# Attention probabilities laid out in row halves, spread by 64-row matmuls

**Trace summary.** How to read it: one execution, slowest core, us unless ns; L and a number is a source line. 1 busy time by engine, 2 the same in 40 slices (tenths; PEclk the granted TensorE clock), 3 DMA queues, 4 the chain that set the end, 5 groups by cost and what they waited for, 6 DMA issues and landing times.

```text
span 1240.1 us, 19788 instructions
## 1 busy us (share of the span) xinstructions
PE 1198.8 (97%) x7428; PEld 1012.1 (82%) x7428; DVE 1028.3 (83%) x1750; ACT 593.5 (48%) x1054; POOL 505.2 (41%) x699
## 2 busy tenths in 40 slices
PE   4698999999999999999999999999999999999998
PEld 3367788787888878788887879888788887978897
DVE  6999888997979789797988979798897879888643
ACT  4234545444554554445454444645454454444443
POOL 7437345152633516363351635425163541506000
PEclk9799999999999999999999999999999999999999
DMA  6002222031222203122221322212132221202131
GB/s 226 1 18 86 69 70 86 19 119 52 86 86 68 87 19 120 51 87 71 67 87 33 104 68 87 68 60 79 52 103 69 83 72 41 98 35 97 59 110 62
DMA packets 34127, 91.64 MB, mean 74 GB/s; under 512 B 4720, under 2 KB 13296, under 8 KB 34032
## 3 DMA queue, kind: packets, MB, share of 16 engines
q1 hardware_dynamic: 30960, 81.99, 19.7%
q0 software_dynamic: 3072, 8.39, 2.2%
HBM read 81.46 MB, written 8.91 MB: 73 GB/s over the span
## 4 chain that ended last, share of the span: by engine, by line
PE 91%; DVE 6%; issue 1%; POOL 1%; ACT 1%; DMA 0%; POOLq 0%; DVEq 0%; SPq 0%
PE psY L1349 33%; PE psH L1334 32%; PE psB L1384 10%; PE psB L1400 4%; PE psA L1431 4%; PE psA L1419 2%; PE psB L1419 2%; DVE ring L293 1%; PE psA L1443 1%; PE psB L1368 1%; PE psA L1368 1%; DVE ring L873 1%; DVE w_lo L794 1%; PE psA L1457 1%; PE psA L1450 0%
## 5 line engine op out<-in xcount | busy, mean ns | idle before, releaser
L1349 PE MATMUL psY<-w_hi,hid_hi 128*128 128x256 f32 x1152 | 326.8, 284 | 1.0 <-DVE hid_lo L810 1.0
L1349 PE MATMUL psY<-w_hi,hid_lo 128*128 128x256 f32 x1152 | 324.3, 282 | 0.0
L1349 PE MATMUL psY<-w_lo,hid_hi 128*128 128x256 f32 x1152 | 324.0, 281 | 0.0
L557 ACT ACTIVATE p_sb<-r_sb 128x512 f32<-128x512 f32 x288 | 180.9, 628 | 263.8 <-DVE r_sb L804 218.8
L559 ACT ACTIVATE hid_hi<-r_sb 128x512 fp32r<-128x512 f32 x288 | 179.4, 623 | 207.7 <-PE psY L1349 205.1
L804 DVE SCALAR_TENSOR_TENSOR r_sb<-psH,cwB 128x512 f32<-128x512 f32 x256 | 173.1, 682 | 80.4 <-PE psH L1334 77.6
L1349 PEld LDWEIGHTS psY<-w_hi,hid_hi 128*128 128x128 f32 x1152 | 217.6, 189 | 21.7 <-DVE hid_lo L810 12.5
L1334 PE MATMUL psH<-xT_hi,w_hi 128*128 128x512 f32 x576 | 230.1, 399 | 0.5 <-ACT r_sb L552 0.5
L1334 PE MATMUL psH<-xT_hi,w_lo 128*128 128x512 f32 x576 | 227.5, 395 | 0.0
L1334 PE MATMUL psH<-xT_lo,w_hi 128*128 128x512 f32 x576 | 226.9, 394 | 0.0
L1349 PEld LDWEIGHTS psY<-w_lo,hid_hi 128*128 128x128 f32 x1152 | 217.4, 189 | 9.3
(11 more groups left out here) (152 smaller groups left out, 1847.5 us busy)
## 6 DMA issues: line engine op xcount, KB each, us to landing
cwB<-cw_dram SPq DMA_DIRECT2D x128, 512.0 KB, 3.7
out<-h SPq DMA_DIRECT2D x32, 256.0 KB, 3.2
xin<-table,idx POOLq DMA_INDIRECT x64, 3.3
ring<-w_t SPq DMA_DIRECT2D x4, 256.0 KB, 4.7
h<-w_t SPq DMA_DIRECT2D x2, 512.0 KB, 8.6
ring<-w_t SPq DMA_DIRECT2D x1, 512.0 KB, 4.8
p_sb<-w_t SPq DMA_DIRECT2D x2, 256.0 KB, 8.0
cwB<-w_t SPq DMA_DIRECT2D x1, 512.0 KB, 8.6
```

Of the source, the lines that this page charges most:

```text
L557: nc.scalar.activation(p_sb[:, n % 2, :], r_sb[:, n % 2, :], ACT.Square)
L1349: last = nc.tensor.matmul(psY[:, j // 2, (j % 2) * D:(j % 2 + 1) * D], hid[a][:, e % R, j * P:(j + 1) * P], W2[b][:, e, :], start=(e == 0 ...
```

**Starting point.**

| what | value |
|---|---|
| time, median of 3 runs | 1239.5 us (1238.7 to 1239.53) |
| profiled execution, span | 1240.1 us |
| PE busy | 1198.8 us (97%), 7428 matmuls |
| DVE busy | 1028.3 us (83%) |
| ACT busy | 593.5 us (48%) |
| chain that ended last | PE 91%, DVE 6%, issue 1%, POOL 1%, ACT 1% |
| spread matmuls (L1419) | 256, 2% of the chain on psA and 2% on psB |

**Reference program.**

```python
h = take(weight, x)                                    # x: (8, 1024) -> (8, 1024, 256)
q, k, v = split(layernorm(h) @ qkv_proj.T + qkv_bias)  # 16 heads of 16
attn = softmax(0.25 * einsum('bld,bmd->blm', q, k), -1)  # l, m: 8 positions
out = einsum('blm,bmd->bld', attn, v)
h = h + out @ out_proj.T + out_bias
h = h + experts(layernorm(h))      # relu(.)^2 experts, top 4 of 16, and a shared one
```

**Modification.** The two query positions of a pair move apart: li now selects rows 0 to 63 or 64 to 127, and within such a half the two head groups ih hold 32 rows each. The high and low halves of one head group and one li thus lie in the same 64 rows. A spread matmul contracts 64 rows: li = 0 the upper row half of the array, li = 1 the lower one. The high and the low half of the probabilities are each written by four instructions on 32 rows, where they were written by two on 64 rows. The spread matrix has half as many columns, and four GpSimd steps on it at the start each cover 32 rows of pattern. The order of the calls is the same on every engine.

```diff
-        spread = sb("spread", [P, L, P], f32r)
+        spread = sb("spread", [P, LP, P], f32r)
...
-                sp_f = rows(r_sb[:, :, :])
+                sp_f = rows(r_sb[:, :, :])[:, 0:LP * P]
...
-                v = sp_f.rearrange("p (a b h d) -> p a b h d", a=LP, b=2, h=HH)
-                for ih in range(KH):
-                    for b in range(2):
-                        link(nc.gpsimd.affine_select(out=v[:, :, b, :, :], in_=v[:, :, b, :, :],
-                                                     compare_op=ALU.not_equal, fill=1.0,
-                                                     base=-(64 * ih + 32 * b), channel_multiplier=1,
-                                                     pattern=[[-HH, LP], [-1, HH], [0, DH]]))
+                v = sp_f.rearrange("p (a h d) -> p a h d", a=LP, h=HH)
+                for quadrant in range(4):
+                    link(nc.gpsimd.affine_select(out=v, in_=v, compare_op=ALU.not_equal, fill=1.0,
+                                                 base=-32 * quadrant, channel_multiplier=1,
+                                                 pattern=[[-HH, LP], [-1, HH], [0, DH]]))
@@ probs_high, ScalarE
                 for ih in range(KH):
-                    rows = slice(64 * ih, 64 * ih + 64)
-                    last = nc.scalar.copy(pr[ih][rows, :], s_sb[rows, :, :].rearrange("p m n -> p (m n)"))
+                    for li in range(2):
+                        mine = slice(64 * li + 32 * ih, 64 * li + 32 * ih + 32)
+                        last = nc.scalar.copy(pr[ih][mine, :], s_sb[mine, :, :].rearrange("p m n -> p (m n)"))
@@ probs_low, VectorE
                 for ih in range(KH):
-                    rows = slice(64 * ih, 64 * ih + 64)
-                    last = nc.vector.tensor_tensor(pr[ih][64 - 64 * ih:128 - 64 * ih, :],
-                                                   s_sb[rows, :, :].rearrange("p m n -> p (m n)"),
-                                                   pr[ih][rows, :].bitcast(f32), ALU.subtract)
+                    for li in range(2):
+                        mine = slice(64 * li + 32 * ih, 64 * li + 32 * ih + 32)
+                        other = slice(64 * li + 32 - 32 * ih, 64 * li + 64 - 32 * ih)
+                        last = nc.vector.tensor_tensor(pr[ih][other, :],
+                                                       s_sb[mine, :, :].rearrange("p m n -> p (m n)"),
+                                                       pr[ih][mine, :].bitcast(f32), ALU.subtract)
@@ score, TensorE
-                        row = 64 * ih + 32 * li
+                        row = 64 * li + 32 * ih
@@ spread_probs, TensorE
                 for li in range(2):
-                    last = nc.tensor.matmul(ps[:, li, :], spread[:, 2 * lp + li, :], pr[ih][:, :],
+                    half = slice(64 * li, 64 * li + 64)
+                    last = nc.tensor.matmul(ps[:, li, :], spread[half, lp, :], pr[ih][half, :],
                                             start=True, stop=True)
```

More of the change, by code:

```diff
@@ L642, in spread_in @@
                 nc.scalar.copy(spread[:, :, :].rearrange("p a b -> p (a b)"),
-                               rows(r_sb[:, :, :])).then_inc(spread_ready, 1)
+                               rows(r_sb[:, :, :])[:, 0:LP * P]).then_inc(spread_ready, 1)
             def period(b):
```

**Effect.** Run time went up by 2.9%.

The change made the kernel slower: 1276.0 us (median of 4 runs, 1275.3 to 1277.9) against 1239.5 us, a ratio of 1.0294 with a 95% interval of 1.0282 to 1.0306. The span of the profiled execution went from 1240.1 to 1274.5 us, 34.4 us more. That is 2 us less than the medians show, because the profiled execution before was a long one: seven later timed runs of the same kernel had spans of 1235.5 to 1239.7 us.

The account below looks back on a forecast made before the run. TensorE, busy 97% of the span, was taken as the bound. Over 15 blocks +21 us of waiting, less 3 to 8 us gained, plus 2 to 3 us in the first block: +17 us, 1256 us, 8 in 10 within 1240 to 1275.

Parts of the forecast that it names:

- the latency of the split instructions: Ahead of a block's first spread matmuls: subtractions end 2.0 us later, holding TensorE some 1.4 us a block.
- the gain of the spread matmuls: TensorE's spread matmuls in each block: side-by-side row halves less changes of tiling, a net gain of 0.4 to 0.8 us.
- The first term: Spread matmuls: row halves side by side drop one stream of about 0.23 us a slot, 8 x 0.23 = 1.8 us a block.
- The second term: Changing tiling in and out around 7 groups of spreads: 0.15 to 0.2 us each, 1.0 to 1.4 us a block.
- The terms of the wait: TensorE held for VectorE: +21 us over 15 blocks, plus 2 to 3 us in the first block.
- the start: First block, where nothing hides the chain: 2 to 3 us more.

**Why the prediction was wrong.**

**The main cause.** Two costs were measured apart. Splitting the two casts and two subtractions ahead of a block's first spread matmuls into four each, on the old row layout and with full-array spreads, took the kernel from 1239.4 to 1268.6 us (+29.2). The 64-row spreads with unsplit casts and subtractions took it to 1253.5 us (+14.1). Together, as the change has them, it is 1276.0 us (+36.6). In a steady block they cost 1.27 and 0.75 us, and the whole change 1.99 us; 13 such blocks make 25.9 us; 8.6 us more are lost in the first three blocks. So the greater part of the loss is the latency of the split instructions, and the smaller part, which the prediction had as a gain, is TensorE time lost around the 64-row spreads.

**Right: slower, and by the latency of the split instructions.** The prediction said that an instruction on 32 rows takes as long as one on 64, that the subtractions would end 2.0 us later and hold TensorE for some 1.4 us in a block. The rows agree: a cast took 618 ns on 64 rows and 618 on 32, and a subtraction 686 and 683. Counted from the sum ahead of the softmax's division (VectorE's `s_sum`, at 601.68 us before and 620.28 after), the subtractions end 5.72 us behind it before and 7.68 us behind it after, 2.0 us more. The stretch of a block that ends with the router's transposes grew by 1.31 us, and the split alone cost 1.27 us. The 1.4 us were put rather than worked out: the prediction's own rows give 1.1 us by the transposes (610.4 for 609.3) and 1.6 us by VectorE (2.0 less its wait of 0.38). The Trainium skill, VectorE: DVE Perf Modes, section on the TRN2 errata, gives a float32 `tensor_tensor` add of N elements in a row as (N + 151) / 0.96 ns. For the subtraction with N = 512 that makes an estimate of 691 ns; the trace agrees within about 1%, with 683 ns on 32 rows and 686 ns on 64.

**Wrong step: the gain of the spread matmuls.** The prediction put the side-by-side row halves at 1.8 us less a block and the changes of tiling at 0.15 to 0.2 us for each of 7 groups, a net gain of 0.4 to 0.8 us. The first term was right: with both matmuls of a slot put in the same row half, so that nothing runs side by side, a lone slot took 0.66 us instead of 0.43. The second term was mis-sized: 0.15 to 0.2 us where 0.40 us were measured. TensorE around a lone slot (one pair of spread matmuls between expert matmuls), first the kernel before, then after:

```profile
617.92 0.28 PE L1349 MATMUL psY<-w_hi,hid_lo 128*128 128x256 f32 x1
618.04 0.63 PE L1419 MATMUL psB<-probs,spread 128*128 128x512 f32 x2
618.51 0.28 PE L1349 MATMUL psY<-w_hi,hid_hi 128*128 128x256 f32 x1
618.63 0.28 PE L1349 MATMUL psY<-w_lo,hid_hi 128*128 128x256 f32 x1
```

```profile
637.86 0.28 PE L1350 MATMUL psY<-w_hi,hid_lo 128*128 128x256 f32 x1
638.07 0.50 PE L1421 MATMUL psB<-probs,spread 64*128 64x512 f32 x2
638.50 0.39 PE L1350 MATMUL psY<-w_hi,hid_hi 128*128 128x256 f32 x1
638.73 0.28 PE L1350 MATMUL psY<-w_lo,hid_hi 128*128 128x256 f32 x1
```

From the start of the matmul ahead of the slot to that of the second one behind it there were 0.71 us before and 0.87 us after. The pair now needs one stream of 0.23 us where it needed two, but time is lost in three places: from the matmul ahead to the pair there are 0.21 instead of 0.12 us, from the pair to the next matmul 0.43 us instead of the one stream of 0.23, and from there to the second matmul 0.23 instead of 0.12 us. That is 0.09 + 0.20 + 0.11 = 0.40 us for going in and out, against 0.23 us saved: a lone slot costs 0.16 to 0.17 us more. The weight loads show a part of it. Before and after:

```profile
618.28 0.19 PEld L1349 LDWEIGHTS psY<-w_hi,hid_hi 128*128 128x128 f32 x1
```

```profile
638.50 0.19 PEld L1350 LDWEIGHTS psY<-w_hi,hid_hi 128*128 128x128 f32 x1 [0.25 <-issue]
```

The load of the weights behind the slot began 0.23 us ahead of its matmul before (618.28 for 618.51), under the running spread; now it begins together with it (638.50 for 638.50). The Trainium skill, TensorEngine Tiling (Array Packing), section Key Properties, says that "Changing tiling mode (not just tile) drains the TensorE"; the trace agrees in that TensorE loses 0.40 us around a lone pair. How much of this is a drain and how much the late load of the weights, no run separates. The kernel has five lone slots and one double one in a block beside slot 0. The double one gained: 0.43 + 0.24 us and 0.19 behind it, 0.86 us, where two slots had been 0.92 us. The sum, 5 x 0.16 - 0.06 = 0.74 us, agrees with the 0.70 us by which that stretch grew. So the term was +0.7 us a block and not -0.4 to -0.8 us.

In the prediction's sum this term stood as a gain of 3 to 8 us in the whole kernel. The 64-row spreads alone cost 10.3 us by the profiled executions and 14.1 us by the medians, so the term was at least 13 us off, which is most of the 19.6 us between the predicted +17 and the measured +36.6 us. The terms of the wait stood at 21 + 2 to 3 us, where the split alone cost 25.2 us by the profiled executions and 29.2 us by the medians.

**Why it was mis-sized.** The price was taken from a row that holds none. The prediction read four transposes of 16 columns, 0.43 us, as 0.23 us of streaming and 0.2 us for changing the tiling in and out. The chain of the kernel before also has eight transposes of all 128 columns (L1368, of the form 128*128 like the matmuls around them, so with no change of tiling). The two kinds cost the same 0.11 us each, 0.87 / 8 and 0.43 / 4:

```profile
578.76 0.87 PE psA L1368 x8
...
586.53 1.85 PE psB L1400 x16
588.39 1.59 PE psH L1334 x6
...
591.40 1.40 PE psH L1334 x6
```

The same chain has a row that does show a way out of a tiling. Behind the 16 score matmuls (`psB` L1400, tiles of 32 columns) six expert matmuls take 1.59 us, where they take 1.40 us elsewhere. That is 0.19 us, as much as behind a 64-row pair in the changed kernel (1.59 or 1.61 us instead of 1.40 or 1.42), and it is only the way out.

**Too small: the start.** The prediction added 2 to 3 us for the first block alone. That block was right: TensorE waited 7.30 us ahead of its first spread before and 9.93 us after. But the second and the third block do not behave like the steady ones either. The wait there went from 0.59 to 2.93 us and from nothing to 2.26 us, where a steady block has 0.60 and 0.49 us:

```profile
100.64 0.50 PE L1421 MATMUL psB<-probs,spread 64*128 64x512 f32 x2 [2.93 <-DVE probs L981]
...
177.80 0.49 PE L1421 MATMUL psB<-probs,spread 64*128 64x512 f32 x2 [2.26 <-DVE probs L981]
```

Together the three waits are 7.2 us longer, of 8.6 us lost by the third projection. They come from the split: with the split alone they are 9.95, 2.92 and 2.26 us and 8.5 us are lost by then, and with the 64-row spreads alone the first two are 7.29 and 0.59 us, the third is absent, and 0.6 us are lost. So the whole of the wait came out near its forecast, 25.2 us by the profiled executions for 23 to 24, partly by luck: 1.27 us a block where 1.4 was put, and more than that in two blocks that were counted as steady.

The granted clock of TensorE from 100 to 110 us, where it had just waited, was 0.83 of full speed (2.4 GHz) before and 0.56 after, close to the lower level of 1.2 GHz. With the split alone it was 0.66, with the 64-row spreads alone 0.75. What this clock costs was not tried by itself, and how the loss at the start divides between wait and clock stays open.

**The casts.** Written as two casts of all 128 rows, with the same values in the end, the changed kernel took 1266.0 us, 10 us less. So within the changed kernel, splitting the casts is worth 10 us. It is less than their 1.25 us a block, since the subtractions then wait for VectorE's own earlier work: the steady block became 0.62 us shorter.

**What to carry to other kernels.**

A 64-row pair between full-array matmuls saves one stream (0.23 us here) and pays for going in and out (0.40 us here). A lone pair lost 0.16 us, two in a row gained 0.06 us; longer runs were not tried. Price such a change from the start of the matmul ahead to that of the second matmul behind, and take the price from a row of the same tiling: check it against a row with no change of tiling before you call a remainder a price. On ScalarE a cast of 512 columns took 618 ns on 32, 64 and 128 rows; on VectorE a subtraction took 683 ns on 32 rows and 686 on 64, and a multiplication 691 ns on 128. So a row layout that doubles the number of instructions doubles their time; where they feed the bottleneck, compare that with the slack that the following wait has. Where groups of 32 rows are to be filled from the same source, one instruction over all rows, followed by the ones that overwrite a part, is shorter: two casts of 128 rows took 1.14 us, four of 32 rows 2.51 us.

**What was not expected of the hardware.**

The first matmul behind a change of tiling is followed by the next one about 0.11 us late, both on the way in and on the way out. In the double slot of the changed kernel there are 0.34 us from the start of the first 64-row pair to that of the second, where a stream of 512 columns takes 0.23 us; and from the first full-array matmul behind them to the second there are 0.34 us as well, where it is 0.23 us from then on.

```profile
634.40 0.50 PE L1421 MATMUL psB<-probs,spread 64*128 64x512 f32 x2
634.74 0.40 PE L1421 MATMUL psA<-probs,spread 64*128 64x512 f32 x2
635.06 0.50 PE L1335 MATMUL psH<-xT_hi,w_hi 128*128 128x512 f32 x1
635.40 0.39 PE L1335 MATMUL psH<-xT_lo,w_hi 128*128 128x512 f32 x1
```

With both matmuls of a slot in the same row half the two slots start 0.57 us apart, where the second one takes 0.47 us: 0.10 us late again, with nothing running side by side. So the 0.34 us does not show that pairs in a longer row would fall short of one stream each. Nor is the delay the tiling's alone: in the kernel before, the first matmul behind eight transposes that change no tiling is followed 0.32 us later (579.38 to 579.70 us). In all these places of the two kernels the weights of the first matmul were loaded only as it began, or 0.02 us ahead.

The score matmuls, whose four column tiles the new row layout visits in another order (0, 64, 32, 96 instead of 0, 32, 64, 96), took 1.85 us for 16 both before and after.
